# One ScalarE table load of the local layer, issued at another place of the step

## The chip, the cores and the metric

The kernel runs on all eight NeuronCores of one Trainium2 chip. Each core computes its share of a twelve-layer decoder without talking to the others inside the stage treated here, and the time of a run is the device time of the slowest core, in microseconds (us). Five engines work side by side and wait for each other through semaphores: TensorE (PE, its weight loads are shown as PEld), VectorE (DVE), ScalarE (ACT), GpSimd (POOL) and SyncE (SP), which issues the transfers.

## What is computed

The change is in one layer, the "local" one (`_L1_ffn` in the reference): six blocks, each a sliding-window attention followed by a feed-forward part. Cut to what matters:

```python
qkv = x @ Wqkv;  q, k, v = split into 16 heads of 64
q = l2norm(q) * qs;  k = l2norm(k) * ksc          # x / max(norm, 1e-12): a square root
q, k = rotary(q), rotary(k)
sim = q k^T * 8 in windows of 32, masked;  attn = softmax(sim)   # an exponential
x = x + (attn v) @ Wo
mu, var = mean and variance of x over the 128 features
xn = (x - mu) / sqrt(var + 1e-05) * g + bln                       # another square root
a, gate = split((xn_shifted) @ W1 + b1)
x = x + (a * gelu(gate)) @ W2 + b2                                # gelu
```

ScalarE computes exponential, square root and gelu from function tables, and one table set is loaded at a time. Squares and copies need no load of their own in this program: the compiled rows below show none ahead of them.

## The kernel before

`l1_ffn` (line 1755) runs 24 units of work, six blocks times four tiles of 128 tokens, as a software pipeline written out by hand. Each engine has one loop `for s in range(STEPS + FFN)` of 27 passes. In pass `s` four units are under way: `a = s` is projected, squared and rotated; `b = s - 1` has its heads turned and its scores taken; `c = s - 2` has its probabilities turned and applied; `e = s - 3` has its feed-forward part. The order within a pass is the order of the calls in that loop, and each engine runs its own list strictly in that order.

On ScalarE a pass in the middle runs: `make_square(a, 0)` (L2032, the squares of the projected queries, 128x1024), two `copy_heads` (L2055, queries), `square_centre(e)` (L2044 and L2045: `csquare` and `hold`), two more `copy_heads` (L2055, keys), `root_std(e)` (L2049, `std`), a load for gelu, `make_square(a, 1)` (L2032 again, the keys' squares), `shift_norm(e)` (L2059, `xn`), `copy_probs` (L2069), `take_gelu` (L2064), a load for the root, `root_lengths` (L2026), `copy_y`, `copy_values`, a load for exponential, `take_exp(b)` (L2078), a load for the root. A load is written as `bring_table` (L210), a one-column activation into the tile `spare`, ahead of which the compiler places the ACT_TABLE_LOAD, if the set is not in yet. So a load shows as two rows of L210.

On TensorE a pass runs: `project(a, 0)` (L1871, it makes what the first square reads), `turn_heads` (L1899) with `centre(e)` (L1957) between, `variance(e)` (L1962), `project(a, 1)` (L1871 again), `spread_std` (L1966), `turn_probs` (L1928), `widen(e)` (L1975, it reads `xn`), `apply(c)` (L1939), `project_values` (L1879), `scores` (L1910, L1916), `narrow` (L1985), `project_out` (L1951). The fourth `turn_heads` waits until the first queries are copied, `variance` waits for `hold`, `project(a, 1)` waits until VectorE has rotated the queries.

On VectorE: `sum_probs(c)` (L2127, behind exponential), `take_rotations(a, 0)` (L2147 to L2149, behind the square), `scale_probs` (L2135), `invert_std` (L2158), `gain_norm` (L2162), the sums of squares (L2154), the second rotation, and the maximum of the scores and its subtraction (L2174, L2178), for which exponential waits.

Of the kernel before, what the change touches and what calls it, by code (L numbers as in the profile page):

```python
# [15 lines left out]
ACT = mybir.ActivationFunctionType  # L16
# [1738 lines left out]
def l1_ffn(core):  # L1755
# [7 lines left out]
    with ExitStack() as mem:  # L1763
# [18 lines left out]
        with core.stage("cleared", "narrowed", "shifted") as (block, cleared, narrowed, shifted):  # L1782
            @block.gpsimd
            def _(pool):
                for a in (k[:, :, 0:WIN], xs[:, :, 0:WIN + 1], mid[:, 0:WIN + 1]):
                    nc.gpsimd.memset(a, 0.0).then_inc(cleared, 1)
                pool.wait_ge(cleared, 3)
# [234 lines left out]
        @block.scalar  # L2022
        def _(act):
            def root_lengths(u):
                act.wait_ge(summed, 2 * u + 2)
                nc.scalar.activation(lengths[:, u % 2], lengths[:, u % 2], ACT.Sqrt).then_inc(rooted, 1)  # L2026

            def make_square(s, kind):
                act.wait_ge(made, 2 * s + kind + 1)
                if s:  # L2030
                    act.wait_ge(summed, 2 * s + kind - 1)
                nc.scalar.activation(square[:, kind, :], made_in, ACT.Square).then_inc(squared, 1)  # L2032

            def copy_values(s):
                if s >= 2:
                    act.wait_ge(values_stored, 16 * (s - 1))
                act.wait_ge(values_made, s + 1)
                nc.scalar.copy(values[:, s % 2], made_in).then_inc(values_copied, 1)

            def square_centre(u):  # L2040
                if depth(u) and tile(u) == 0:
                    act.wait_ge(ffn_loaded, 64 * depth(u))
                act.wait_ge(centred, u + 1)
                nc.scalar.activation(csquare, small(1), ACT.Square).then_inc(centre_squared, 1)  # L2044
                nc.scalar.activation(hold, small(1), ACT.Copy, scale=vec[:, depth(u) % 2, 0:1]).then_inc(held, 1)  # L2045

            def root_std(u):
                act.wait_ge(var_done, u + 1)
                nc.scalar.activation(std, small(2)[:, 0:1], ACT.Sqrt, bias=eps).then_inc(std_rooted, 1)  # L2049

            def copy_heads(u, i):
                act.wait_ge(heads_turned, 4 * u + i + 1)
                part = i % 2
                dst = k[:, 4 * part:4 * part + 4, WIN + P * tile(u):WIN + P * tile(u) + P] if i >= 2 else q[:, 4 * part:4 * part + 4, :]
                nc.scalar.copy(dst, four((4, 6, 7, 4)[i])).then_inc(heads_copied, 1)  # L2055

            def shift_norm(u):
                act.wait_ge(gained, u + 1)
                nc.scalar.activation(xn, hold, ACT.Identity, bias=vec[:, depth(u) % 2, 1:2]).then_inc(normed, 1)  # L2059

            def take_gelu(u):
                act.wait_ge(gate_done, u + 1)
                for j, m in PARTS:
                    ins = nc.scalar.activation(gelu[0:m, j, :], core.bank(2)[0:m, P * j:P * j + P], ACT.Gelu, bias=vec[0:m, depth(u) % 2, 6 + j:7 + j])  # L2064
                ins.then_inc(gelu_done, 1)

            def copy_probs(u, i):
                act.wait_ge(probs_turned, 2 * u + i + 1)
                nc.scalar.copy(turned[:, 4 * i:4 * i + 4, :], four(6 + i)).then_inc(probs_copied, 1)  # L2069

            def copy_y(u):
                act.wait_ge(y_done, u + 1)
                for odd in range(2):
                    nc.scalar.copy(y[:, 4 * odd:4 * odd + 4, :], four(6 + odd)).then_inc(y_copied, 1)

            def take_exp(u):
                act.wait_ge(max_taken, u + 1)
                nc.scalar.activation(score, score, ACT.Exp).then_inc(probs_ready, 1)  # L2078

            for s in range(STEPS + FFN):  # L2080
                a, b, c, e = s, s - SCORES, s - VALUES, s - FFN
                if live(a):
                    make_square(a, 0)
                if live(b):
                    copy_heads(b, 0)
                    copy_heads(b, 1)
                if live(e):
                    square_centre(e)
                if live(b):
                    copy_heads(b, 2)  # L2090
                    copy_heads(b, 3)
                if live(e):
                    root_std(e)
                    core.bring_table(ACT.Gelu)
                if live(a):
                    make_square(a, 1)
                if live(e):
                    shift_norm(e)
                if live(c):
                    copy_probs(c, 0)  # L2100
                    copy_probs(c, 1)
                if live(e):
                    take_gelu(e)
                if live(a):
                    core.bring_table(ACT.Sqrt)
                    root_lengths(a)
                if live(c):
                    copy_y(c)
                if live(a):
                    copy_values(a)  # L2110
                if live(b):
                    core.bring_table(ACT.Exp)
                    take_exp(b)
                    core.bring_table(ACT.Sqrt)

        @block.vector
        def _(dve):
# [873 lines left out]
```

## Time and profile before

| | |
|---|---|
| median of 3 runs | 1497.13 us (1496.21 to 1545.36) |
| the profiled execution, device time | 1505.46 us |
| its span on the slowest core (core 4) | 1503.7 us |
| spans of the eight cores | 1484.9 to 1503.7 us |
| busy on core 4: PE, DVE, ACT, POOL | 78%, 54%, 52%, 18% |
| the local layer on core 4, from its first square to its last root | 530.4 to 1049 us |

The profiled execution is 8.3 us above the median of the runs. In the timeline a row gives the start, the busy time, the engine, the line, the operation with its tiles, and in brackets how long the engine had been idle before it and what ended that. Consecutive instructions of one kind are merged (x4), so a row with a count is longer than one instruction. Rows can overlap a little at their ends, since an engine starts an instruction while the one before it drains. PEclk is the granted TensorE clock as a share of 2.4 GHz.

### The profile page before, as it was taken

The page shows a single profiled execution, that of the slowest core. Times are in us where ns is not written, and L with a number is a line of the kernel's source. Part 1 is how long each engine was busy: PE and PEld are TensorE (multiplying, and loading weights), DVE is VectorE, ACT ScalarE, POOL GpSimd, SP SyncE. Part 2 cuts the span into 40 slices and gives each one's busy share as a digit, 9 for nine tenths or more (in the row PEclk, how much of TensorE's full clock was granted, in tenths as well). Part 3 has the DMA queues.
Part 4 walks back from the last instruction along what each step waited for, and adds up shares of the span by engine and source line. Part 5 has one row for each costly group of instructions (what it writes and reads, how often), then busy time and mean ns, then how long its engine had stood idle before and what let it go on. Part 6 is the DMA issues. An engine that isn't in the chain of part 4 may idle for free. (4 is left out here: it accounts for less than half of the span.)

```text
span 1503.7 us, 30707 instructions; the slowest of 8 cores (1484.9 to 1503.7 us)
## 1 busy us (share of the span) xinstructions
PE 1171.1 (78%) x11732; PEld 823.4 (55%) x11732; DVE 817.1 (54%) x1944; ACT 775.1 (52%) x1499; POOL 272.6 (18%) x195
## 2 busy tenths in 40 slices
PE   4796789994788867888999989986444878859864
PEld 1785565653446525666666666666322446526753
DVE  4432334553774357767777777773234974334342
ACT  3211332223666526777777777776223876515342
POOL 1220000000000054354544444440000000001010
PEclk8785678885898889999999999999555998868885
DMA  2000018001000033435253533331168304100000
GB/s 58 12 1 1 1 53 264 2 1 59 26 1 1 1 105 104 127 92 154 58 160 72 160 86 89 84 86 31 41 177 229 113 1 124 50 1 0 1 1 3
DMA packets 58835, 98.88 MB, mean 66 GB/s; under 512 B 9303, under 2 KB 35665, under 8 KB 57377
## 3 DMA queue, kind: packets, MB, share of 16 engines
q1 hardware_dynamic: 57457, 96.40, 22.8%
q8 instruction: 95, 1.56, 0.5%
q10 hardware_dynamic: 1232, 0.50, 0.2%
q14 instruction: 51, 0.42, 0.1%
HBM read 73.09 MB, written 23.79 MB: 64 GB/s over the span
## 5 line engine op out<-in xcount | busy, mean ns | idle before, releaser
L2245 POOL TENSOR_TENSOR rows<-rows,sined 128x1024 f32<-128x1024 f32 x48 | 112.9, 2352 | 206.7 <-DVE sined L2149 206.7
L210 ACT ACT_TABLE_LOAD x104 | 133.4, 1283 | 32.3 <-PEq L145 30.6
L1525 PE MATMUL ps<-work,prob 128*128 128x128 f32 (+1 forms) x768 | 124.4, 289 | 17.6 <-ACT prob L1563 11.9
L1871 PE MATMUL ps<-Wqkv,shifted 128*128 128x512 f32 x192 | 115.4, 733 | 23.3 <-DVE sined L2149 19.0
L1525 PEld LDWEIGHTS ps<-work,prob 128*128 128x128 f32 (+1 forms) x768 | 98.4, 151 | 59.0 <-ACT prob L1563 36.8
L1589 DVE TENSOR_REDUCE top<-ps 128x1 f32<-128x512 f32 (+1 forms) x128 | 72.7, 580 | 62.3 <-PE ps L1516 62.2
L1563 ACT ACTIVATE prob<-ps,top 128x154 f32<-128x154 f32 (+1 forms) x192 | 83.6, 494 | 21.3 <-DVE top L1589 20.8
L1436 POOL MEMSET values<- 77x1024 f32 (+1 forms) x3 | 3.7, 1233 | 496.6 <-PEq L145 496.6
L2240 POOL TENSOR_TENSOR rows<-rows,lengths 128x1024 f32<-128x1024 f32 x48 | 91.1, 1901 | 13.8 <-DVE lengths L2123 12.1
L1516 PE MATMUL ps<-keys,queries 72*128 72x512 bf16 x128 | 53.9, 431 | 43.8 <-DMA keys<-keys_parts 26.2
L1490 ACT COPY turned<-ps 128x512 f32<-128x512 f32 (+1 forms) x128 | 73.7, 578 | 22.9 <-PE ps L1525 22.5
L2147 DVE TENSOR_TENSOR rows<-ps,table 128x1024 f32<-128x1024 f32 x48 | 58.5, 1220 | 44.0 <-ACT square L2032 44.0
L2032 ACT ACTIVATE square<-ps 128x1024 f32<-128x1024 f32 x48 | 48.8, 1016 | 46.8 <-PE ps L1871 46.8
L1899 PE MATMUL ps<-work,rows 128*128 128x128 f32 x384 | 55.1, 277 | 20.2 <-ACT queries L2055 20.1
L1871 PEld LDWEIGHTS ps<-Wqkv,shifted 128*128 128x128 f32 x192 | 37.4, 215 | 56.8 <-issue 31.2
L1280 ACT ACTIVATE gated<-ps 128x512 f32<-128x512 f32 x36 | 21.5, 597 | 86.7 <-PE ps L1237 86.7
L1899 PEld LDWEIGHTS ps<-work,rows 128*128 128x128 f32 x384 | 43.9, 141 | 38.2 <-ACT queries L2055 25.8
L2174 DVE TENSOR_REDUCE top<-ps 128x16 f32<-128x1024 f32 x24 | 29.4, 1224 | 53.0 <-PE ps L1916 53.0
L2154 DVE TENSOR_REDUCE lengths<-square 128x16 f32<-128x1024 f32 x48 | 58.0, 1208 | 0.0
L1879 PE MATMUL ps<-Wqkv,shifted 128*128 128x512 f32 x96 | 49.1, 635 | 7.1 <-DVE sined L2149 7.1
L1563 ACT ACTIVATE prob<-masked,top 128x512 f32<-128x512 f32 x64 | 46.2, 722 | 14.4 <-DVE top L1600 14.4
L1293 DVE TENSOR_TENSOR hidden<-ps,gated 128x512 f32<-128x512 f32 x36 | 24.9, 691 | 51.1 <-ACT gated L1280 51.1
(540 smaller groups left out, 2707.6 us busy)
## 6 DMA issues: line engine op xcount, KB each, us to landing
by_window<-values_of_tokens SPq DMA_DIRECT2D x48, 512.0 KB, 6.4
values_of_tokens<-values SPq DMA_DIRECT2D x24, 512.0 KB, 3.9
Wqkv<-in_L_ffn_Wqkv SPq DMA_DIRECT2D x6, 1536.0 KB, 9.7
relative<-rows SPq DMA_DIRECT2D x32, 288.0 KB, 5.3
window<-relative SPq DMA_DIRECT2D x16, 512.0 KB, 6.9
Wo<-in_L_ffn_Wo SPq DMA_DIRECT2D x6, 512.0 KB, 8.1
gate<-in_L_ffn_gate SPq DMA_DIRECT2D x9, 256.0 KB, 7.7
up<-in_L_ffn_up SPq DMA_DIRECT2D x9, 256.0 KB, 7.6
```

What stands on the lines that cost most here:

```text
L210: self.nc.scalar.activation(self.spare[:, self.tables - 1:self.tables], self.const["cols"][:, 0:1], func)
L1490: copy(turned[:, quad % 2, h % QUAD:h % QUAD + G, :, P * t:P * t + P], turned_at(i)).then_inc(done, 1)
L1516: mm = nc.tensor.matmul(score(i), lhsT, rhs, start=not mask, stop=True)
L1525: mm = nc.tensor.transpose(turned_at(i)[:, g, k, :], prob[:, i % PR, g, a:a + m], core.const["ident"])
L1563: ins = nc.scalar.activation(prob[:, i % PR, g, :], src[:, g, :], ACT.Exp, bias=top[:, i % PR, g:g + 1])
L1589: nc.vector.reduce_max(best, score(i), AX, negate=True).then_inc(max_found, 1)
L1871: mm = nc.tensor.matmul(core.bank(half), xs[:, depth(s) % 2, WIN + P * tile(s):WIN + P * tile(s) + P], Wqkv[:, depth(s) % 2, first:first + ...
L1899: mm = nc.tensor.transpose(core.bank(bank)[:, P * c:P * c + P], rows[:, (2 * u + side) % 4, P * (4 * part + c):P * (4 * part + c) + P], co ...
L2147: nc.vector.tensor_tensor(out, a, tab(0, 0, D64), ALU.mult)
L2154: nc.vector.reduce_sum(lengths[:, s % 2, kind, :], by_head(square[:, kind, :]), AX).then_inc(summed, 1)
L2240: nc.gpsimd.tensor_tensor(a, a, per_head(lengths[:, u % 2, kind, :]), ALU.mult).then_inc(scaled, 1)
L2245: nc.gpsimd.tensor_tensor(a, a, sined[:, kind, :], ALU.add).then_inc(added, 1)
```

## The change

`core.bring_table(ACT.Sqrt)` is taken from behind `take_exp(b)` and put behind `square_centre(e)`:

```diff
                 if live(e):
                     square_centre(e)
+                    core.bring_table(ACT.Sqrt)
                 if live(b):
                     copy_heads(b, 2)
                     copy_heads(b, 3)
@@
                 if live(b):
                     core.bring_table(ACT.Exp)
                     take_exp(b)
-                    core.bring_table(ACT.Sqrt)
```

Only ScalarE's list changes; the rows of the other four engines stay as they were. The first place is a pass in the middle, on ScalarE, from exponential on (names: `ps` is the PSUM tile, `square<-ps` the squares, `spare` the one-column activation of `bring_table`). Before:

```order
L2078 ACTIVATE ps<-ps 128x1024
L210 ACT_TABLE_LOAD
L210 ACTIVATE spare<-work 128x1
L2032 ACTIVATE square<-ps 128x1024
L2055 COPY queries<-ps 128x512 x2
L2044 ACTIVATE csquare<-ps 128x128
L2045 ACTIVATE hold<-ps,vec 128x128
L2055 COPY keys<-ps 128x4x128 x2
L2049 ACTIVATE std<-ps,work 128x1
L210 ACT_TABLE_LOAD
L210 ACTIVATE spare<-work 128x1
```

The same place in the changed kernel:

```order
L2078 ACTIVATE ps<-ps 128x1024
L2032 ACTIVATE square<-ps 128x1024
L2055 COPY queries<-ps 128x512 x2
L2044 ACTIVATE csquare<-ps 128x128
L2045 ACTIVATE hold<-ps,vec 128x128
L210 ACT_TABLE_LOAD
L210 ACTIVATE spare<-work 128x1
L2055 COPY keys<-ps 128x4x128 x2
L2049 ACTIVATE std<-ps,work 128x1
L210 ACT_TABLE_LOAD
L210 ACTIVATE spare<-work 128x1
```

The load and its `spare` have moved past the square, the two copies of queries, `csquare` and `hold`; they now stand ahead of the copies of keys. The second place is ScalarE's list in the pass `s = 2`, where no unit `e` is live yet and so nothing asks for the root's table until the lengths. Before:

```order
L210 ACT_TABLE_LOAD
L210 ACTIVATE spare<-work 128x1
L2032 ACTIVATE square<-ps 128x1024
L2055 COPY queries<-ps 128x512 x2
L2055 COPY keys<-ps 128x4x128 x2
L2032 ACTIVATE square<-ps 128x1024
L2069 COPY turned<-ps 128x512 x2
L210 ACTIVATE spare<-work 128x1
L2026 ACTIVATE lengths<-lengths 128x32
```

And in the changed kernel:

```order
L2032 ACTIVATE square<-ps 128x1024
L2055 COPY queries<-ps 128x512 x2
L2055 COPY keys<-ps 128x4x128 x2
L2032 ACTIVATE square<-ps 128x1024
L2069 COPY turned<-ps 128x512 x2
L210 ACT_TABLE_LOAD
L210 ACTIVATE spare<-work 128x1
L2026 ACTIVATE lengths<-lengths 128x32
```

Here the load has moved from the head of the pass to just ahead of the lengths' root. The number of ScalarE's rows is the same in both kernels.

## Rows read from the trace of the kernel before

**Rows 1.** Windows, core 4: each from one exponential to the next; columns in the header.

```profile
core 4: us, PE busy (x) PEld busy (x) DVE busy (x) ACT busy (x) POOL busy (x), PEclk, DMA share, GB/s
562.84:582.77 19.93, 14.32 (x303) 9.46 (x301) 13.59 (x16) 11.11 (x18) 11.19 (x7) 0.91 0.31 81
582.77:603.73 20.96, 18.51 (x334) 13.26 (x333) 15.04 (x25) 15.74 (x29) 7.58 (x6) 0.92 0.45 128
...
709.53:728.90 19.37, 17.61 (x337) 13.11 (x337) 15.07 (x25) 15.73 (x28) 9.04 (x7) 1.00 0.32 84
...
790.34:810.82 20.48, 18.76 (x335) 13.92 (x334) 15.17 (x25) 15.88 (x28) 9.09 (x7) 0.92 0.30 79
...
893.35:914.26 20.91, 19.04 (x335) 13.51 (x334) 15.15 (x25) 15.73 (x28) 11.56 (x9) 0.92 0.29 77
...
996.38:1015.76 19.38, 17.35 (x336) 12.86 (x335) 15.16 (x25) 15.73 (x28) 9.98 (x5) 1.00 0.32 83
```

**Rows 2.** Timeline of ScalarE in the pass whose exponential starts at 790.34 us.

```profile
790.34 1.01 ACT L2078 ACTIVATE ps<-ps 128x1024 f32<-128x1024 f32 x1 [1.92 <-DVE ps L2178]
791.37 1.28 ACT L210 ACT_TABLE_LOAD   x1
792.66 0.20 ACT L210 ACTIVATE spare<-work 128x1 f32<-128x1 f32 x1
792.77 1.01 ACT L2032 ACTIVATE square<-ps 128x1024 f32<-128x1024 f32 x1
...
794.78 0.39 ACT L2045 ACTIVATE hold<-ps,vec 128x128 f32<-128x128 f32 x1
795.03 1.10 ACT L2055 COPY keys<-ps 128x512 f32<-128x512 f32 x2
795.98 0.32 ACT L2049 ACTIVATE std<-ps,work 128x1 f32<-128x1 f32 x1
...
797.61 0.20 ACT L210 ACTIVATE spare<-work 128x1 f32<-128x1 f32 x1
799.24 1.02 ACT L2032 ACTIVATE square<-ps 128x1024 f32<-128x1024 f32 x1 [1.42 <-PE ps L1871]
800.16 0.39 ACT L2059 ACTIVATE xn<-hold,vec 128x128 f32<-128x128 f32 x1
```

**Rows 3.** Timeline of TensorE in the same pass.

```profile
790.14 1.88 PE L1871 MATMUL ps<-Wqkv,shifted 128*128 128x512 f32 x4
...
794.30 0.66 PE L1899 MATMUL ps<-work,rows 128*128 128x128 f32 x4 [0.75 <-ACT queries L2055]
795.32 0.35 PE L1962 MATMUL ps<-work,csquare 128*128 128x1 f32 x2 [0.36 <-ACT hold L2045]
796.28 2.92 PE L1871 MATMUL ps<-Wqkv,shifted 128*128 128x512 f32 x4 [0.61 <-DVE sined L2149]
```

**Rows 4.** Timeline of VectorE in the same pass.

```profile
793.81 1.23 DVE L2147 TENSOR_TENSOR rows<-ps,table 128x1024 f32<-128x1024 f32 x1 [1.20 <-ACT square L2032]
...
797.56 0.15 DVE L2158 RECIPROCAL std<-std 128x1 f32<-128x1 f32 x1
```

**Rows 5.** Windows of 1 us in an equal pass, core 4; columns as in group 1.

```profile
774.00:775.00 1.00, 0.64 (x6) 0.43 (x5) 1.00 (x2) 1.00 (x4) 0.00 (x0) 1.00 0.93 219
...
778.00:779.00 1.00, 1.00 (x4) 0.48 (x3) 0.00 (x0) 0.24 (x1) 0.17 (x1) 0.50 1.01 430
```

**Rows 6.** Timeline of the pass whose exponential starts at 709.53 us.

```profile
711.96 1.01 ACT L2032 ACTIVATE square<-ps 128x1024 f32<-128x1024 f32 x1
...
713.49 0.66 PE L1899 MATMUL ps<-work,rows 128*128 128x128 f32 x4 [0.49 <-ACT queries L2055]
...
715.47 1.98 PE L1871 MATMUL ps<-Wqkv,shifted 128*128 128x512 f32 x4 [0.61 <-DVE sined L2149]
...
717.49 1.02 ACT L2032 ACTIVATE square<-ps 128x1024 f32<-128x1024 f32 x1 [0.49 <-PE ps L1871]
...
717.51 1.04 PE L1928 MATMUL ps<-work,prob 128*128 128x128 f32 x8
...
718.86 1.59 PE L1975 MATMUL ps<-xn,W 128*128 128x128 f32 x12 [0.31 <-ACT xn L2059]
```

**Rows 7.** Timeline of TensorE, `project(a, 0)` of the passes s = 2 and s = 3.

```profile
560.21 1.98 PE L1871 MATMUL ps<-Wqkv,shifted 128*128 128x512 f32 x4
...
582.03 1.88 PE L1871 MATMUL ps<-Wqkv,shifted 128*128 128x512 f32 x4
```

**Rows 8.** The page's costliest groups: busy time, mean ns of one, idle time before.

```profile
L210 ACT ACT_TABLE_LOAD x104 | 133.4, 1283 | 32.3 <-PEq L145 30.6
```

## The prediction

> **What bounds the stage now.** I read the windows first. On core 4 the stretch from the second to the last exponential but one, 562.84 to 1015.76 us, holds 22 passes of 20.6 us on average [rows 1]. They come in two kinds: 6 of the 22 have a PEclk of 1.00, and the shortest of those take 19.37 us; 16 have 0.90 to 0.92, mostly 20.48 us (a full pass of that kind is the row 790.34) or some 20.91 us (893.35). TensorE is busy 18.76 of 20.48 us, ScalarE 15.88: neither is full, so the order of waits matters.
>
> Then the timeline of one pass. Exponential ends at 790.34 + 1.01 = 791.35. The table load follows at 791.37, its `spare` at 792.66, and the square starts at 792.77 [rows 2]. VectorE has waited 1.20 us for that square when it starts the rotation at 793.81 [rows 4], and TensorE's second projection waits 0.61 us for the rotation [rows 3]. So the load lies on the path. But what the square reads, the first projection, ends only at 790.14 + 1.88 = 792.02 [rows 3]; the second square starts 0.04 after its projection (796.28 + 2.92 = 799.20, 799.24) [rows 2, 3]. **Without the load the square starts at 792.06, 0.71 us earlier, not 1.40.** Above nothing else holds it: exponential is done 0.7 us before.
>
> **What the load costs at its new place.** It starts behind `hold`, which ends at 794.78 + 0.39 = 795.17; at the old place a load starts 0.02 after the end of the instruction ahead, and the next real instruction starts 1.40 after the load (791.37 to 792.77). Keys then start 1.56 us later than now (795.03 to 795.17 + 0.02 + 1.40 = 796.59) against the first square [rows 2]. Bounds: not under 1.28 + 0.20 = 1.48; above, one more load's length, 2.84. I take 1.56, as all 104 loads have a mean of 1283 ns [rows 8]. The load is always issued with ScalarE busy on both sides, so it isn't hidden by idle time there; what hides it is the wait ahead of the second square. Behind it stand the copies of keys (read first behind the second projection, which in the changed pass ends after 797.5 us; they are done a microsecond before), `std`, the gelu load, the second square and `xn`. `std` moves by -0.71 + 1.56 = 0.85 to end at 797.15; its reader on VectorE runs now at 797.56 behind the scaled probabilities [rows 4], so this is covered too.
>
> The second square: ScalarE could take it now at 797.61 + 0.11 = 797.72, 4.95 after the first one; it waits 1.42 us longer for the projection. After the change ScalarE reaches it 4.95 + 1.56 = 6.51 after the first, at 792.06 + 6.51 = 798.57, that is 8.23 after the start of exponential.
>
> **The two kinds of pass.** In the pass at full clock the second square stands at 717.49 - 709.53 = 7.96, held by a projection of 1.98 us with 0.49 us of idle ScalarE [rows 6]; `xn` follows, and `widen` waits 0.31 us for it at 718.86, so TensorE hangs on ScalarE there. Then 8.23 makes this pass 0.27 us *longer*: 19.64 instead of 19.37. In the pass at 790.34 the projection takes 2.92 instead of 1.98 us: the granted clock reads 0.50 (1.2 GHz) for some 3 us, here in an equal pass at 778 us, where it still read 1.00 (2.4 GHz) at 774 [rows 5]. TensorE is then the later one up to `widen`, and if the clock still falls the pass gains the whole 0.71.
>
> **Does the clock still fall?** In the pass of 790.34, TensorE sat idle 0.75 + 0.36 + 0.61 = 1.72 us between the two projections before it fell [rows 3]. In the full-clock pass the first of these waits was 0.49 and the last 0.61 [rows 6]. The 0.75 is the wait for the copies of queries, right behind the square; 0.71 earlier it shrinks to 0.04, and the sum to 1.01 us, clearly below either kind. No pass of the trace shows so little idle time there, so it can't be read off; the bounds are that the clock falls as often as now, or never. As the sum falls well below that of the passes that kept 2.4 GHz, I take never.
>
> **The sum, core 4, against its own span of 1503.7 us.** Pass s = 2 (562.84): the projection ended at 560.21 + 1.98 = 562.19 [rows 7], before exponential ended, so the square moves the whole 1.40; the load that now stands ahead of the lengths lies in ScalarE's wait there: -1.4. Pass s = 3 (582.77): the projection ended at 583.91 [rows 7], the square moves from 2.43 to 1.18 after exponential, the second square to 7.69 against 7.96: 19.37 - 0.27 = 19.10 instead of 20.96: -1.9. Of the other 20 passes 14 lose their half clock: nine of the 20.48 kind give back 1.11 each, five of the 20.91 kind 1.54 each: -17.7. All 20 pay 0.27: +5.4. Passes with other waits of their own (up to 22.3 us) keep these. Behind the last full pass the load only changes places within busy ScalarE: 0. Together **-15.6 us**. The cores share no work here and the spans differ by little, so I take the same from each, and from the median: 1497.13 - 15.6 = 1481.5 us. (The profiled execution took 1505.46, 8.3 more; by it the same sum gives 1489.9.)
>
> A rule speaks against the change. The rows say that a load costs 1.28 us plus `spare` [rows 2, 8], with no gap behind it. The Trainium skill (ScalarE: Activation LUTs, What ACT_TABLE_LOAD costs) adds a drain of 1.38 us to the load of 1283 ns; by its 2.66 us the insertion would be 2.94, 20 passes would pay 27.6 us more, and the time would be an estimated 1509 us. This trace agrees with the 1283 and shows no such drain here.
>
> **Rivals.**
> - *The clock still falls as often.* 14 passes gain 0.71 each, 6 lose 0.27, the first two gain 1.4 and 1.25: -11 us, 1486. For it: I have no pass with 1.01 us of idle time. Chance 0.18.
> - *The clock falls at a new place, and it gets no faster.* At full clock TensorE ends `turn_probs` 1.10 after the projection (717.51 + 1.04 against 715.47 + 1.98) [rows 6], in the new pass at 798.65, and `widen` starts behind `xn` at 798.57 + 0.92 + 0.39 + 0.06 = 799.94: 1.29 us idle instead of 0.31. If half clock then hits `widen`, `apply` and the values, all on the path, each fall costs 1.11 to 1.54 as now; from 12 of 20 passes on all is given back, and at 14 with 1.27 on average it is 1481.5 + 17.8 = 1499. Against it: these 1.29 us are less than the 1.72. Chance 0.1.
> - *The load takes longer behind `hold`.* From 0.78 us more (15.6 / 20) the change loses. With one more load's length, 1.28: +25.6, 1507. Against it: 104 loads of 1283 ns [rows 8] behind many kinds of instruction. The Trainium skill's page (ScalarE: Activation LUTs) gives a time near this one. Chance 0.05.
> - *It does nothing.* Another wait, such as the transfers of values into windows, sets the pass, 1494 to 1499. In the pass shown no transfer ends a wait. Chance 0.07.
>
> **Chances and range.** The forecast, no fall of the clock in most passes, has 0.6 and reaches from 1475 (the first passes keep full clock too, and the extra waits shrink) to 1485. With the first rival that is 0.78; with the lower part of the mixtures the range 1475 to 1492 holds 8 in 10. About 2% (30 us) is what a measurement of this kernel tells from no change; the largest gain that the rows allow, 20 passes by 0.71 and the clock, stays below it, and so does nearly every loss: 0.02 faster, 0.95 within, 0.03 slower.
>
> **What will show it.** Right: the first square about 1.7 us behind the start of exponential, at the end of the projection; two L210 rows behind `hold`; the second square at 8.2 without a wait for TensorE; PEclk of 1.00 and 19.6 us in most passes; `widen` waiting over 1 us for `xn`. Wrong: passes of 19.8 or 20.2 with a PEclk of 0.92 (first rival), half clock under `widen` or `apply` (second), more than 1.3 us from the load to `spare` (third).

## The result, and the profile after

| | before | changed |
|---|---|---|
| median, six runs each | 1493.97 us | 1479.29 us |
| the profiled execution, device time | 1505.46 us | 1479.29 us |
| its span, slowest core (core 4 in both) | 1503.7 us | 1477.4 us |
| spans of the cores | 1484.9 to 1503.7 us | 1467.3 to 1477.4 us |
| granted clock, mean of a core | 0.825 to 0.842 | 0.846 to 0.855 |

The ratio of the runs is 0.9898, 95% interval 0.9866 to 0.9929: 14.7 us less by the medians, where 15.6 were forecast; 1479.29 lies in the range and 2.2 us below the point. (The point stands on 1497.13 us, the median of three runs of the kernel before; by the 1493.97 of six the same sum gives 1478.4.) Some executions of every kernel here are disturbed (one die at a lower clock, the run some per cent longer); the ratios, and the times given with the experiments, leave these out.

The two profiled executions differ by more, 26.2 us, and this isn't all the change's. On core 4 the first exponential of the layer (the prediction calls it the second) stands at 562.84 us before and at 552.28 after, so 10.6 us lie ahead of the first instruction that the change moves. The stretch that the prediction summed, 22 passes, is the one to compare, as a whole and pass by pass. Windows, core 4, the changed kernel:

```profile
core 4: us, PE busy (x) PEld busy (x) DVE busy (x) ACT busy (x) POOL busy (x), PEclk, DMA share, GB/s
552.28:991.17 438.89, 383.59 (x7317) 280.25 (x7315) 335.68 (x520) 342.34 (x605) 211.37 (x138) 0.99 0.40 109
...
552.28:571.48 19.20, 15.19 (x303) 10.18 (x301) 13.50 (x16) 11.15 (x17) 10.97 (x6) 0.82 0.34 84
571.48:590.54 19.06, 16.88 (x334) 12.58 (x333) 15.20 (x25) 15.77 (x29) 7.59 (x6) 1.00 0.49 141
...
670.76:693.41 22.65, 17.66 (x329) 12.69 (x328) 15.43 (x24) 15.77 (x29) 9.09 (x7) 0.98 0.53 154
693.41:714.92 21.51, 19.32 (x342) 14.34 (x341) 15.26 (x25) 15.77 (x29) 9.06 (x7) 0.95 0.26 69
...
773.70:793.29 19.59, 17.40 (x335) 12.77 (x334) 15.35 (x24) 15.77 (x28) 9.09 (x7) 1.00 0.32 83
```

The reader is to see two things. The stretch is 438.89 us long, where it was 452.92: 14.0 less. Over all eight cores its mean went from 452.5 to 438.8 us, 13.7 less, so core 4 stands for the others. And the PEclk, 0.90 to 0.92 in 16 of 22 passes before [rows 1], reads 1.00 in 19 of 22 now. Of the three that are lower, one is the pass s = 2 (0.82), and the other two share one fall of the clock, behind an idle time of TensorE of 2.31 us that the trace puts down to issue, and not to a wait for another engine (timeline):

```profile
691.36 0.49 PE L1985 MATMUL ps<-prod,W 85*128 85x128 f32 x2 [2.31 <-issue]
691.68 3.02 PE L1951 MATMUL ps<-y,Wo 128*128 128x128 f32 x16
```

`project_out` behind it takes 3.02 us, where a plain pass has 1.95. A plain pass takes 19.59 us; 20.48 before, or 19.37 where the clock had held.

The plain pass on ScalarE, from the timeline:

```profile
773.70 1.01 ACT L2078 ACTIVATE ps<-ps 128x1024 f32<-128x1024 f32 x1 [1.92 <-DVE ps L2178]
775.41 1.03 ACT L2032 ACTIVATE square<-ps 128x1024 f32<-128x1024 f32 x1 [0.70 <-PE ps L1871]
...
777.45 0.39 ACT L2045 ACTIVATE hold<-ps,vec 128x128 f32<-128x128 f32 x1
...
777.86 1.28 ACT L210 ACT_TABLE_LOAD   x1
...
779.15 0.20 ACT L210 ACTIVATE spare<-work 128x1 f32<-128x1 f32 x1
779.26 1.06 ACT L2055 COPY keys<-ps 128x512 f32<-128x512 f32 x2
780.20 0.28 ACT L2049 ACTIVATE std<-ps,work 128x1 f32<-128x1 f32 x1
...
781.90 1.01 ACT L2032 ACTIVATE square<-ps 128x1024 f32<-128x1024 f32 x1
782.80 0.39 ACT L2059 ACTIVATE xn<-hold,vec 128x128 f32<-128x128 f32 x1
```

The first square now waits for its projection and starts 1.71 us behind the start of exponential (2.43 before); the wait of 0.70 is the one forecast. The load stands behind `hold`. The second square has no wait ahead of it any more: ScalarE reaches it 8.20 us after exponential and TensorE has been done by then. TensorE in the same pass:

```profile
776.31 1.31 PE L1899 MATMUL ps<-work,rows 128*128 128x128 f32 x8
...
777.98 0.35 PE L1962 MATMUL ps<-work,csquare 128*128 128x1 f32 x2 [0.36 <-ACT hold L2045]
...
778.95 1.98 PE L1871 MATMUL ps<-Wqkv,shifted 128*128 128x512 f32 x4 [0.61 <-DVE sined L2149]
...
783.25 1.59 PE L1975 MATMUL ps<-xn,W 128*128 128x128 f32 x12 [1.16 <-ACT xn L2059]
```

The 0.75 us ahead of the fourth turned heads [rows 3] are gone: the last two groups have merged into one row of eight. The second projection takes 1.98 us instead of 2.92. In place of these waits stands a new one, 1.16 us ahead of `widen`, for `xn`. The page's groups show the same over the whole run (busy time, mean ns of one, idle time before and what ended it):

```profile
L1871 PE MATMUL ps<-Wqkv,shifted 128*128 128x512 f32 x192 | 98.9, 640 | 23.5 <-DVE sined L2149 19.2
...
L1975 PE MATMUL ps<-xn,W 128*128 128x128 f32 (+1 forms) x288 | 41.2, 297 | 25.4 <-ACT xn L2059 25.4
L1899 PE MATMUL ps<-work,rows 128*128 128x128 f32 x384 | 54.5, 276 | 3.3 <-ACT queries L2055 2.1
```

The projections' mean was 733 ns and their busy time 115.4 us; the turned heads had waited 20.1 us for queries, and `widen` 4.4 us for `xn`. So 18 us of waiting have left one place and 21 us have come up at another; the gain is the 16.5 us that the projections no longer spend at half clock (-18 + 21 - 16.5 = -13.5, near the 14.0 of the stretch).

### The profile page after: what moved, and what is told of

Its sections match the earlier page's. It is cut to its first block and busy times, and to the rows that moved or that the text cites. A ratio compares the mean times of both kernels' runs of the same rounds, so it can differ in the third digit from the quotient of the medians.

```text
span 1477.4 us, 30707 instructions; the slowest of 8 cores (1467.3 to 1477.4 us)
## 1 busy us (share of the span) xinstructions
PE 1139.4 (77%) x11732; PEld 802.3 (54%) x11732; DVE 821.0 (56%) x1944; ACT 775.0 (52%) x1499; POOL 273.1 (18%) x195
## 3 DMA queue, kind: packets, MB, share of 16 engines
q8 instruction: 95, 1.56, 0.4%
## 5 line engine op out<-in xcount | busy, mean ns | idle before, releaser
L210 ACT ACT_TABLE_LOAD x105 | 134.7, 1283 | 31.9 <-PEq L145 30.1
L1871 PE MATMUL ps<-Wqkv,shifted 128*128 128x512 f32 x192 | 98.9, 640 | 23.5 <-DVE sined L2149 19.2
L1490 ACT COPY turned<-ps 128x512 f32<-128x512 f32 (+1 forms) x128 | 73.8, 578 | 22.7 <-PE ps L1525 22.2
L1871 PEld LDWEIGHTS ps<-Wqkv,shifted 128*128 128x128 f32 x192 | 34.4, 199 | 54.0 <-issue 28.3
L1975 PE MATMUL ps<-xn,W 128*128 128x128 f32 (+1 forms) x288 | 41.2, 297 | 25.4 <-ACT xn L2059 25.4
L1879 PE MATMUL ps<-Wqkv,shifted 128*128 128x512 f32 x96 | 49.9, 644 | 7.1 <-DVE sined L2149 7.1
```

The source lines that it names most:

```text
L210: self.nc.scalar.activation(self.spare[:, self.tables - 1:self.tables], self.const["cols"][:, 0:1], func)
L1490: copy(turned[:, quad % 2, h % QUAD:h % QUAD + G, :, P * t:P * t + P], turned_at(i)).then_inc(done, 1)
L1871: mm = nc.tensor.matmul(core.bank(half), xs[:, depth(s) % 2, WIN + P * tile(s):WIN + P * tile(s) + P], Wqkv[:, depth(s) % 2, first:first + ...
```

## The experiments

Two theories fit the result up to here. Mine: most of the gain is TensorE's clock, which no longer falls since the idle time between the two projections has shrunk; the load itself gives 0.71 us at the front, and its new place makes ScalarE the bound. The rival: the gain is just the 0.71 us by which the first square moves up, times 20 passes, 14.2 us, very near the 14.7 measured, and the clock is by the way. The two other places of the load, the one group of transposes done twice and gelu's late load on the changed kernel ran on one chip (median of before 1493.00 us), the other four runs on another one (1510.81 us); rows are those of core 4 on the first chip and of core 0 on the second.

### The load behind the keys

```diff
                 if live(e):
                     square_centre(e)
-                    core.bring_table(ACT.Sqrt)
                 if live(b):
                     copy_heads(b, 2)
                     copy_heads(b, 3)
                 if live(e):
+                    core.bring_table(ACT.Sqrt)
                     root_std(e)
```

> The changed kernel with the moved load two copies further on, behind the keys and ahead of std. Theory (ScalarE's stretch from the first square to the second is one continuous chain, 6.5 us long, so the load's place in it doesn't matter as long as it is behind hold): passes of 19.6 us and a PEclk of 1.00 as in the changed kernel, the second square 8.2 us after exponential, ratio to the kernel before 0.990, within 0.3% of the changed kernel. Rival (the place behind hold matters, since it uses a wait of ScalarE on TensorE there): std and what follows come later, passes of 20 us or more, ratio 0.995 to 1.000.

Measured: ratio 0.992, interval 0.9898 to 0.9942, against 0.9898 of the changed kernel; the same stretch of core 4 takes 436.85 us (438.89). Timeline of one pass on ScalarE:

```profile
790.34 1.01 ACT L2078 ACTIVATE ps<-ps 128x1024 f32<-128x1024 f32 x1 [1.92 <-DVE ps L2178]
...
795.46 1.28 ACT L210 ACT_TABLE_LOAD   x1
...
798.53 1.01 ACT L2032 ACTIVATE square<-ps 128x1024 f32<-128x1024 f32 x1
```

The load moved past two copies, and the second square is still at 8.19 us. Between `hold` and `std` its place makes no difference: the stretch is one chain of ScalarE, as the sum took it.

### The load ahead of the centred tile's squares

```diff
                 if live(e):
+                    core.bring_table(ACT.Sqrt)
                     square_centre(e)
-                    core.bring_table(ACT.Sqrt)
```

> The changed kernel with the moved load between the queries' copies and the squares of the centred tile. The load is off the way from exponential to the first square just as in the changed kernel, but hold comes 1.5 us later, and TensorE, which needs hold for the variance ahead of its second projection, waits about 0.95 us longer: some 1.95 us idle between the projections instead of 1.0. Theory (most of the gain is TensorE's clock, which falls after such idle time): the clock falls in most passes again, passes of 20.5 us or more, the second square 9 us or more after exponential, ratio to the kernel before 0.998 to 1.010. Rival (the gain is the 0.71 us by which the first square moves up, times 20 passes): the second square stays where ScalarE's chain puts it, 8.2 us, passes of 19.6 us, ratio 0.990.

Measured: 1493.15 and 1493.48 us, the kernel before 1493.00: nothing is gained (no interval was worked out for this run). The timeline of one pass:

```profile
712.86 1.02 ACT L2032 ACTIVATE square<-ps 128x1024 f32<-128x1024 f32 x1 [0.71 <-PE ps L1871]
...
714.87 1.28 ACT L210 ACT_TABLE_LOAD   x1
...
716.93 0.35 PE L1962 MATMUL ps<-work,csquare 128*128 128x1 f32 x2 [1.86 <-ACT hold L2045]
717.14 3.66 PE L1871 MATMUL ps<-Wqkv,shifted 128*128 128x512 f32 x4
...
720.84 1.03 ACT L2032 ACTIVATE square<-ps 128x1024 f32<-128x1024 f32 x1 [1.41 <-PE ps L1871]
```

The first square has moved up exactly as in the changed kernel (1.72 us after exponential), and ScalarE has the same work in front of the second one. But TensorE now sits 1.86 us at the variance, the projection behind it takes 3.66 us, and the second square comes at 9.70. The stretch of core 4 is 449.83 us long at a PEclk of 0.95, within 1% of the kernel before (452.92, 0.94). The rival falls here: the load is off the path and the gain is not there.

The pass shown is one of 12 of the 20 steady passes of core 4 (the 22 without the first two) in which the clock fell. The other 8 kept a PEclk of 1.00 with the same wait at the variance; the next pass is one (window, then timeline):

```profile
732.25:751.84 19.59, 17.19 (x335) 12.69 (x334) 15.26 (x24) 15.74 (x29) 9.11 (x7) 1.00 0.51 138
738.04 0.35 PE L1962 MATMUL ps<-work,csquare 128*128 128x1 f32 x2 [1.86 <-ACT hold L2045]
```

It takes 19.59 us, as in the changed kernel, and its second square stands at 8.19. So the late `hold` costs nothing by itself: the passes of this run differ by the clock. They also show that an idle time of this size doesn't bring the clock down every time.

### The kernel before, with TensorE kept at work

```diff
-                for c in range(4):
+                for c in 2 * list(range(4)) if i == 2 else range(4):
                     mm = nc.tensor.transpose(core.bank(bank)[...], rows[...], core.const["ident"])
```

This is the kernel before with one group of transposes done twice, and a second run with two groups done twice (`if i >= 2`). No load is moved.

> The kernel before, with the load where it was, on the path; TensorE does the third group of turned heads twice (four 128x128 transposes more, 0.55 us) in the 0.75 us in which it waits for the queries' copies. Theory (the half clock after 1.72 us of idle time costs 14 passes 1.1 to 1.5 us each): with some 1.2 us of idle time the clock stays at 1.00, passes of 19.4 us, the second square at 7.96 us, ratio 0.988 to 0.991 with no load moved. Rival (the gain comes from the load leaving the way to the square): nothing is gained, passes of 20.5 us on average, ratio 1.000 to 1.003.

> The kernel before, with the third and the fourth group of turned heads each done twice on TensorE: some 1.1 us of the 1.72 us of idle time between the two projections is filled, no load is moved. With the third group alone the clock fell in 5 of 22 passes instead of 16. Theory (the idle time decides on the clock, the clock on the pass): with 0.6 to 0.7 us of idle time left it falls in none or one, passes of 19.4 us, ratio 0.986 to 0.990. Rival (filling helps no further, or the doubled work delays the variance and what follows): ratio 0.994 or above.

Measured with one group: ratio 0.9936, interval 0.9912 to 0.9959, a gain, but less than expected. The clock fell in 5 of the 20 steady passes of core 4 (with the pass s = 2 in 6 of 22; the expectation of the second run says 5), where it had fallen in 14 before, with 1.28 us of idle time left (0.31 + 0.36 + 0.61):

```profile
717.04 0.66 PE L1899 MATMUL ps<-work,rows 128*128 128x128 f32 x4 [0.31 <-ACT queries L2055]
718.06 0.35 PE L1962 MATMUL ps<-work,csquare 128*128 128x1 f32 x2 [0.36 <-ACT hold L2045]
719.02 1.98 PE L1871 MATMUL ps<-Wqkv,shifted 128*128 128x512 f32 x4 [0.61 <-DVE sined L2149]
```

Measured with two groups: 1492.76 and 1494.08 us against a median of 1510.81 on that chip, quotient 0.988 (my division; no interval was worked out). TensorE and ScalarE in one pass of core 0:

```profile
732.87 1.09 PE L1899 MATMUL ps<-work,rows 128*128 128x128 f32 x8 [0.32 <-ACT queries L2055]
...
733.89 0.35 PE L1962 MATMUL ps<-work,csquare 128*128 128x1 f32 x2
...
734.85 1.98 PE L1871 MATMUL ps<-Wqkv,shifted 128*128 128x512 f32 x4 [0.61 <-DVE sined L2149]
...
736.87 1.03 ACT L2032 ACTIVATE square<-ps 128x1024 f32<-128x1024 f32 x1 [0.49 <-PE ps L1871]
```

and its whole stretch of 22 passes as one window:

```profile
552.67:986.07 433.40, 398.60 (x7493) 300.20 (x7491) 331.84 (x520) 342.06 (x607) 211.45 (x138) 0.99 0.41 110
```

Idle time is down to 0.93 us (0.6 to 0.7 were expected), and behind the pass s = 2 the clock of core 0 didn't fall once; the plain pass takes 19.37 us, which is the full-clock pass of the kernel before to the last digit. 176 extra transposes in this stretch, and the load still on the path, give as much as the changed kernel or a little more. So keeping the clock up is worth the gain by itself.

### The changed kernel with gelu's load late, twice, and the same on the kernel before

```diff
                     root_std(e)
-                    core.bring_table(ACT.Gelu)
@@ behind copy_probs(c, 1)
                 if live(e):
+                    core.bring_table(ACT.Gelu)
                     take_gelu(e)
```

> The changed kernel, with gelu's load (1.49 us with its spare) moved from behind std to behind the probabilities' copies, right ahead of gelu. Theory (after the change ScalarE's chain from the first square to the second, 6.5 us, sets the pass at full clock, and the projection would allow the second square at 7.2 instead of 8.2 us after exponential): the chain falls to 5.0 us, TensorE sets the pass, passes of 18.7 us, the ratio to the kernel before 0.977 to 0.980. Rival (something else already holds the pass at 19.6, or gelu, which comes 1.5 us later against xn, holds back the narrowing): passes of 19.6 us or more, ratio 0.990 or above.

> The kernel before, with gelu's load moved from behind std to behind the probabilities' copies, as in the run that gained most, but with the root's load left behind exponential. Theory (before the change ScalarE waits 0.5 to 1.4 us for TensorE ahead of the second square, so a load less in that stretch only makes this wait longer): the second square stays at 7.96 us or later, passes as before, ratio 0.998 to 1.003. Rival (gelu's load is better placed late whatever stands ahead): passes about 0.9 us shorter, ratio 0.987 to 0.990.

On the changed kernel, measured: ratio 0.9867, interval 0.9828 to 0.9906. One pass:

```profile
731.50 1.01 ACT L2078 ACTIVATE ps<-ps 128x1024 f32<-128x1024 f32 x1 [1.83 <-DVE ps L2178]
...
738.77 1.02 ACT L2032 ACTIVATE square<-ps 128x1024 f32<-128x1024 f32 x1 [0.49 <-PE ps L1871]
...
740.13 1.59 PE L1975 MATMUL ps<-xn,W 128*128 128x128 f32 x12 [0.24 <-ACT xn L2059]
```

The second square comes at 7.27 us, TensorE ends the wait ahead of it again, `widen` waits 0.24 instead of 1.16 us, and the plain pass takes 18.68 us as expected. The ratio is still above the expected 0.977 to 0.980: three passes of core 4 stretch to 22.3 to 22.7 us, with idle times of TensorE at issue of 1.70 to 2.24 us (2.24 at 899.59 us) and the half clock behind them. They take back part of the gain: the 20 steady passes take 392.5 us, 18.9 above 20 times 18.68.

On the kernel before, measured: ratio 1.0013, interval 0.9971 to 1.0055. The wait just grows:

```profile
591.44 1.01 ACT L2078 ACTIVATE ps<-ps 128x1024 f32<-128x1024 f32 x1 [1.85 <-DVE ps L2178]
...
599.40 1.03 ACT L2032 ACTIVATE square<-ps 128x1024 f32<-128x1024 f32 x1 [2.00 <-PE ps L1871]
```

The second square stays at 7.96 us. So ScalarE's chain wasn't the bound before and became it by the change.

### The changed kernel and this variant on one chip

> The changed kernel once more, on the same chip as the variant with gelu's load behind the probabilities' copies. Theory: ratio 0.990, passes of 19.6 us, ScalarE as the chain from the first square to the second. Rival (its gain over the kernel before came from the chip or the hour): ratio above 0.995.

> The variant with gelu's load behind the probabilities' copies, on the same chip as the changed kernel. Theory: passes of 18.7 us, but passes in which TensorE waits at issue keep their extra time and now meet a half clock behind it, so 0.6 to 1.2% faster than the changed kernel, ratio to the kernel before 0.978 to 0.985. Rival (the issue waits take the whole gain): ratio within 0.3% of the changed kernel's.

Measured: 0.9926 (0.9892 to 0.996) for the changed kernel, 0.9837 (0.9788 to 0.9886) for the variant. The gain of the change holds on the second chip, and the variant is the faster of the two there, with intervals that touch no common value. On the first chip only the load behind the keys stands beside it, and there the intervals overlap (0.9828 to 0.9906 against 0.9898 to 0.9942). It is the best version found here.

## Why the prediction was right, and where it missed

**The front.** "0.71 us earlier, not 1.40" holds: the square starts 1.71 us after exponential and waits for TensorE, in every plain pass.

**The price of the new place.** Taken as 1.56 us; keys start 3.85 us behind the first square (779.26 - 775.41) instead of 2.26, so 1.59. (They are done 0.6 us before the second projection ends, 780.32 against 780.93, and not a microsecond; it cost nothing.) The second square was put at 8.23 and stands at 8.20. The pass was put at 19.64 and takes 19.59. From the start of the load to the keys are 1.40 us, as at the old place. The Trainium skill (ScalarE: Activation LUTs, What ACT_TABLE_LOAD costs) gives 1283 ns for the load, which agrees, and a drain behind it, which no row here shows; by its sum of 2.66 us the estimate was 1509 us, and the measurement decides against it.

**The clock.** "I take never" held but for one fall in the 20 steady passes of core 4. This was the step with no row behind it, and it carried the sum. The reason given for it was weaker than the result: the full-clock pass with only 0.49 us ahead of the turned heads [rows 6] is the one exception among six. The other five passes at a PEclk of 1.00 have 0.75 or 0.80 there, the same idle time as the passes that fell (window, then timeline, of the kernel before):

```profile
935.25:954.62 19.37, 17.34 (x335) 12.85 (x334) 15.16 (x25) 15.73 (x28) 9.09 (x7) 1.00 0.35 85
939.21 0.66 PE L1899 MATMUL ps<-work,rows 128*128 128x128 f32 x4 [0.75 <-ACT queries L2055]
941.19 1.98 PE L1871 MATMUL ps<-Wqkv,shifted 128*128 128x512 f32 x4 [0.61 <-DVE sined L2149]
```

So the idle time didn't tell the two kinds of pass apart, and that 1.01 us would be little enough was in part luck. What decides in which pass the clock falls stays open; how often it falls went with the idle time. Of the 160 steady passes of all eight cores, a PEclk below 0.97 stands in 95 before (1.72 us idle between the projections), 88 with the load ahead of the centred tile (1.86), 47 with one group done twice (1.28), 2 with two groups (0.93) and 5 in the changed kernel (0.97). These last 2 and 5 all stand behind an idle time at issue of 1.57 us or more. The run with the late `hold` and the two runs with repeated transposes show the step from both sides: idle time back, clock back down; idle time filled, gain without the change.

**The second rival.** The new wait was priced at 1.29 us and is 1.16; the clock did not fall behind it. That too is shown by the PEclk of 1.00 of the plain passes.

**What missed.** The pass s = 2 was to give 1.4 us and gave 0.73 (19.93 to 19.20), though its square did move up by 1.5 us (to 0.92 after exponential). TensorE waits 1.81 us there for the heads and 1.52 for the rotation (3.01 and 1.32 before), less in all, and still the clock reads half from about 556 to 562.6 us, twice as long as before, over the second projection (3.78 us) and into `turn_probs`:

```profile
554.75 0.66 PE L1899 MATMUL ps<-work,rows 128*128 128x128 f32 x4 [1.81 <-ACT queries L2055]
...
556.93 3.78 PE L1871 MATMUL ps<-Wqkv,shifted 128*128 128x512 f32 x4 [1.52 <-DVE sined L2149]
560.50 1.91 PE L1928 MATMUL ps<-work,prob 128*128 128x128 f32 x8
```

The prediction took the move as a gain of its full size where the clock was already low. In the run with the load ahead of the centred tile, whose list in this pass is the same, it took 18.26 us at a PEclk of 0.91 (0.82 here, 0.91 before), so the 1.4 are there when the clock lets them through. Why it stays low for longer is not shown. The other term that missed are the passes with waits of their own, which were to "keep these": 400.63 us of 20 steady passes are 8.8 above 20 times 19.59; before they were 6.9 above the sum of 6 passes of 19.37, 9 of 20.48 and 5 of 20.91. The largest, the pass to 693.41 us with its 2.31 us at issue and the half clock behind it, takes 22.65 and the next 21.51. Twenty passes gave 11.4 us (412.03 to 400.63) for 12.3 forecast. All in all 14.0 for 15.6 on core 4. Behind the last full pass the forecast was 0: from the exponential at 1015.76 to the next one it was 16.49 us at a PEclk of 1.00, and now it is 17.01 (991.17 to 1008.18) at 0.90: TensorE waits 2.39 us in one piece for `std` there, where it had waited 0.85, 0.36 and 0.88. (On six of the eight cores this pass read 0.90 or 0.91 before the change too.)

One sum of the ranges is wrong as well: 20 passes by 0.71 us and the 17.7 of the clock are 31.9 us, not below the 30 named as the limit. No part of the forecast rests on it but the chance of 0.02.

## What to carry to other kernels

When a wait ahead of TensorE is shortened, price it twice: once as the wait, and once by what the granted clock does in the work behind it; here the second part was the larger, and a row of windows with the PEclk of each pass shows it at once. A load moved off one path lands on another: add up the engine's whole chain to the next point where another engine waits for it, at full clock and at half, since the same move was worth -0.9 us in one kind of pass (20.48 to 19.59) and +0.2 in the other (19.37 to 19.59). And if a change moves the bound to another engine, look at what else that engine carries in the same stretch: a load that cost nothing before was worth 0.9 us a pass afterwards.

## What was not expected of the hardware

Work that computes nothing new made the kernel faster: with four transposes more a pass the ratio was 0.9936, with eight the medians' quotient was 0.988. The idle times of TensorE at issue are not new with the change: on core 4 they reach 1.31 us in the local layer of the kernel before, 2.31 in the changed kernel and 2.24 in the variant with passes of 18.7 us, but on core 7 of the kernel before they reach 2.53 (at 615.65 us), and 3.44 in the variant (at 838.59 us). What sets them was not tried.
